# Gathers and grams take turns: waits between GpSimd and TensorE, and rests of GpSimd, in a recommendation tower

## The chip, the cores and the metric

The kernel runs on one core of one Trainium2 chip. The metric is the device time of an execution in microseconds (us); lower is better.

## The reference

For each of 2048 samples, 32 embedding tables give one row of 128 numbers each, by the sample's ids. The 32 rows are multiplied with one another, the upper triangle of these products (496 numbers) and 16 dense numbers go through three dense layers:

```python
e = jnp.stack([tbl_0[ids[:, 0]], ..., tbl_31[ids[:, 31]]], axis=1)      # [2048, 32, 128]
dot_products = jnp.einsum('bfd,bgd->bfg', e, e)
iu, ju = jnp.triu_indices(32, k=1)
z = dot_products[:, iu, ju]                                             # [2048, 496]
h = jnp.concatenate([z, dense_ctx], axis=1)                             # [2048, 512]
h = jnp.maximum(h @ W_top1 + b_top1, 0.0)                               # 512
h = jnp.maximum(h @ W_top2 + b_top2, 0.0)                               # 256
y = h @ W_top3                                                          # 1
```

All of it is float32.

## The kernel before

The samples are cut into 16 tiles of 128, and two tiles t = 0, 1 make a pair; there are eight pairs, numbered 0 to 7 (`last`). Twelve of the tables with 1000 rows are held on chip: their rows are picked by matmuls with one-hot matrices (`select`, L295; six units of two tables for each pair, 32 matmuls a unit). VectorE makes the one-hot matrices (`compare`, L665) from ids that SyncE loads. The rows of the other 20 tables are gathered from memory: for each tile GpSimd issues 20 indirect DMAs of 128 rows each into `gathered` (L262), in five chunks of four. So a pair has ten chunks, 0 to 9: 0 to 4 belong to tile 0 and 5 to 9 to tile 1. `gathered` has room for one pair only. A gather's semaphore `chunk_in[t][c]` says that it has landed.

TensorE transposes each chunk (`turn`, L268) and with that raises `chunk_turned`. GpSimd waits for `chunk_turned` of the same chunk of the pair before (L258) ahead of the four gathers of a chunk; that is its only wait in the steady state. ScalarE moves the turned chunk into `rows_T` (`move_chunk`) and raises `chunk_moved`; it does the same for the selected rows (`move_unit`).

When all rows of a tile stand in `rows_T`, TensorE multiplies each sample's 32 rows with themselves. That is the gram: `gram_doubles` (L322) for tile 0, two samples a matmul, and `gram_singles` (L332) for tile 1, one sample a matmul. Both end with a raise of `gram_done`, so `gram_done` is 2p + 1 after the first gram of pair p and 2p + 2 after its second. VectorE then transposes the products out of PSUM (`turn_doubles`, `turn_singles`), merges them and adds the dense numbers; TensorE transposes them once more (`turn_pairs`) and does the three layers (L367, L375, L356) for the pair before.

Each engine runs its own program in the order in which it is written; semaphores alone tie the programs together. The order on TensorE for pair p, in words: chunk 0, unit 2, chunk 1, the products of tile 0 of pair p - 1, unit 3, chunks 2 and 3, unit 4, the products of tile 1 of pair p - 1, chunk 4, unit 5, chunk 5, layer 1 of pair p - 1, first gram, chunks 6 and 7, unit 0 of pair p + 1, chunks 8 and 9, unit 1 of pair p + 1, layer 2 of pair p - 1, second gram, layer 3. The first pair and the last have orders of their own: in the first the tables are loaded and split between the units, and in the last the layers are done tile by tile.

Of the kernel before, what the change touches and what calls it, by code (L numbers as in the profile page):

```python
# [11 lines left out]
P = 128  # L12
# [10 lines left out]
CHUNK = 4  # L23
CHUNKS = [(c, min(CHUNK, N_GATH - c)) for c in range(0, N_GATH, CHUNK)]
NC = len(CHUNKS)
PAIR = 2 * P
Q = P // 4
UNITS = N_SEL // 2
UNIT_SLOTS = 2
HALF_SLOTS = 3  # L30
RAW_SLOTS = 4

# [32 lines left out]
def dlrm_tower(nc, dense, ids, ids_selected, tables_selected, tables_gathered,  # L65
# [4 lines left out]
    last = n_pairs - 1  # L70
# [4 lines left out]
    with ExitStack() as ctx:  # L75
        def sb(name, shape, dt=F32):
            return ctx.enter_context(nc.sbuf_tensor(name, shape, dt))
# [4 lines left out]
        def sem(name):  # L82
            return ctx.enter_context(nc.semaphore(name))
# [7 lines left out]

        onehot = sb("onehot", [P, HALF_SLOTS, K_HALF, 2, PAIR], F32R)
        id_rows = sb("id_rows", [P, UNIT_SLOTS, 2, PAIR], I32)
        tile_ids = sb("tile_ids", [P, n_tiles, N_GATH], I32)
# [9 lines left out]
        b1_sb, b2_sb, w3_sb = vectors[:, 0:K2], vectors[:, K2:K2 + K3], vectors[:, K2 + K3:]  # L104
        x0 = sb("x0", [P, K1, PAIR])
        x1 = sb("x1", [P, K2, PAIR])

        x2 = x0[:, 0:K3, :]
        y_sb = x1[:, 0, 0:2 * Q].rearrange("p (t s) -> p t s", t=2)
# [44 lines left out]
        chunk_in = [[sem(f"chunk_in{b}_{c}") for c in range(NC)] for b in range(2)]  # L154
# [5 lines left out]
        chunk_turned = sem("chunk_turned")  # L160
        chunk_moved = sem("chunk_moved")
        gram_done = sem("gram_done")
        gram_read = sem("gram_read")
        pairs_merged = sem("pairs_merged")
        pairs_ready = sem("pairs_ready")
# [16 lines left out]
        def at(i, o, per_pair, more=0):  # L182

            return i * per_pair + (o * per_pair + more)
# [10 lines left out]
        @block.sync  # L195
        def _(sp):
            def load_id_rows(i, o, u):

                slot = u % UNIT_SLOTS
                if u >= UNIT_SLOTS:  # L200
                    sp.wait_ge(onehot_ready, at(i, o, 2 * UNITS, 2 * (u - UNIT_SLOTS + 1)))
                elif not known_first(i, o):
                    sp.wait_ge(onehot_ready, at(i, o - 1, 2 * UNITS, 2 * (u + UNITS - UNIT_SLOTS + 1)))
                rows = ids_selected[2 * u:2 * u + 2, bass.ds(at(i, o, PAIR), PAIR)]
                sp.dma_start(id_rows[:, slot, :, :], rows.unsqueeze(0).broadcast_to([P, 2, PAIR])
                             ).then_inc(id_row_in[slot], 16)

            def load_table(f):

                if f >= RAW_SLOTS:  # L210
                    sp.wait_ge(table_ready, f - RAW_SLOTS + 1)
                sp.dma_start(raw(f)[0:SEL_P16, :], tables_selected[f, 0:SEL_P16, :]).then_inc(table_in[f], 16)
                sp.dma_start(raw(f)[SEL_P16:SEL_P, :], tables_selected[f, SEL_P16:SEL_P, :]
                             ).then_inc(table_in[f], 16)

            sp.dma_start(row_no[:, :], row_numbers).then_inc(row_no_in, 16)
            load_id_rows(0, 0, 0)
            load_table(0)
            load_table(1)
            load_id_rows(0, 0, 1)  # L220
            load_table(2)
            sp.dma_start(ident[:, :], identity).then_inc(ident_in, 16)
            load_table(3)
            for u in range(2, UNITS):

                load_table(2 * u)
                load_id_rows(0, 0, u)
                load_table(2 * u + 1)
            sp.dma_start(mask[:, :, :], upper_mask).then_inc(consts_in, 16)
            for q in range(4):  # L230

                sp.dma_start(dense_sb[32 * q:32 * q + 32, :, :],
                             dense.rearrange("(t s q) k -> q s t k", s=P // 4, q=4)[q]).then_inc(consts_in, 16)
            load_id_rows(0, 1, 0)
            load_id_rows(0, 1, 1)
            for src, dst in ((w1.rearrange("(k p) n -> p k n", p=P), w1_sb[:, :, :]),
                             (w2.rearrange("(k p) n -> p k n", p=P), w2_sb[:, :, :]),
                             (w3, w3_sb[:, :]), (b1, b1_sb[:, :]), (b2, b2_sb[:, :])):
                sp.dma_start(dst, src).then_inc(weights_in, 16)
            for u in range(2, UNITS):  # L240
                load_id_rows(0, 1, u)
            with sp.Fori(0, n_pairs - 2) as i:
                for u in range(UNITS):
                    load_id_rows(i, 2, u)
            sp.wait_ge(out_stored, n_pairs * 16)

        @block.gpsimd
        def _(pool):
            for p in range(n_pairs):
                for t in range(2):  # L250
                    if p == 0 and t == 0:
                        pool.wait_ge(first_ids_in, 16)
                    elif p == 0:
                        pool.wait_ge(tile_ids_in, 16)
                    for c, (first, n) in enumerate(CHUNKS):
                        if p > 0:

                            pool.wait_ge(chunk_turned, 2 * NC * (p - 1) + NC * t + c + 1)  # L258
                        pool.nop(nofuse=True)
                        for g in range(first, first + n):  # L260
                            slot_id = tile_ids[:, 2 * p + t, g:g + 1]
                            nc.gpsimd.indirect_dma_start(  # L262
                                gathered[:, t, g, :], None, tables_gathered[g],
                                bass.IndirectOffsetOnAxis(ap=slot_id, axis=0)).then_inc(chunk_in[t][c], 16)

        @block.tensor
        def _(pe):
# [47 lines left out]
            def gram_waits(i, o, t):  # L315
                pe.wait_ge(chunk_moved, at(i, o, 2 * NC, NC * (t + 1)))
                pe.wait_ge(sel_moved, at(i, o, UNITS, UNITS))
                if not (known_first(i, o) and t == 0):

                    pe.wait_ge(gram_read, at(i, o, 2, t))  # L320

            def gram_doubles(t):  # L322


                for s in range(P // 4):
                    for j in range(2):
                        rows = rows_T[:, t, 4 * s + 2 * j:4 * s + 2 * j + 2, :].rearrange("p a g -> p (a g)")
                        last_op = nc.tensor.matmul(gram_ps[64 * j:64 * j + 64, 64 * s:64 * s + 64], rows, rows,  # L328
                                                   start=True, stop=True)
                last_op.then_inc(gram_done, 1)  # L330

            def gram_singles(t, half):  # L332

                for s in range(half * P // 8, (half + 1) * P // 8):
                    for j in range(4):
                        rows = rows_T[:, t, 4 * s + j, :]
                        last_op = nc.tensor.matmul(singles()[32 * j:32 * j + 32, s, :], rows, rows,  # L337
                                                   start=True, stop=True)
                if half == 1:
                    last_op.then_inc(gram_done, 1)  # L340
# [38 lines left out]
            def to_first_gram(i, o):  # L379


                turn(i, o, 0)
                select(i, o, 2)
                turn(i, o, 1)
                pe.wait_ge(chunk_moved, at(i, o, 2 * NC, 1))
                turn_pairs(i, o - 1, 0, pairs_bank[0])
                select(i, o, 3)
                turn(i, o, 2)
                turn(i, o, 3)
                select(i, o, 4)  # L390
                pe.wait_ge(chunk_moved, at(i, o, 2 * NC, 3))
                turn_pairs(i, o - 1, 1, pairs_bank[1])
                turn(i, o, 4)
                select(i, o, 5)
                turn(i, o, 5)
                for m in range(2):

                    pe.wait_ge(chunk_moved, at(i, o, 2 * NC, 5 + m))
                    layer1(i, o - 1, m)
                gram_waits(i, o, 0)  # L400
                gram_doubles(0)
                turn(i, o, 6)
                turn(i, o, 7)
# [18 lines left out]
            with pe.Fori(0, n_pairs - 2) as i:  # L422
                to_first_gram(i, 1)
                select(i, 2, 0)
                turn(i, 1, 8)
                turn(i, 1, 9)
                select(i, 2, 1)

                pe.wait_ge(chunk_moved, at(i, 1, 2 * NC, 9))
                layer2(i, 0)  # L430
                gram_waits(i, 1, 1)
                gram_singles(1, 0)
                gram_singles(1, 1)

                layer3(i, 0)
# [228 lines left out]
        def _(dve):  # L664
            def compare(i, o, u, halves=(0, 1)):  # L665
                slot = u % UNIT_SLOTS
                dve.wait_ge(id_row_in[slot], at(i, o, 16 * UNITS // UNIT_SLOTS, 16 * (u // UNIT_SLOTS + 1)))
                for h in halves:
                    if not (known_first(i, o) and 2 * u + h < HALF_SLOTS):

# [139 lines left out]
```

## Time and profile before

| what | value |
|---|---|
| timed runs | 434.58, 430.58, 432.86 us; median 432.86 us |
| span of the profiled execution | 624.6 us |
| TensorE matmul busy, of the span | 455.0 us, 73% |
| VectorE busy | 305.0 us, 49% |
| GpSimd busy | 308.8 us, 49% |
| ScalarE busy | 122.1 us, 20% |
| mean granted clock of TensorE | 0.828 of full speed |

The median is of three executions without a profile. For the profiled execution only its span is listed, from the first instruction to the last, and no time of its own beside it. It is much longer than the timed ones, so its durations have to be read stretch by stretch.

### The profile page before, as it was taken

The numbers are of one execution on the slowest core, as the hardware profiler recorded it, in microseconds if no ns is written. First come the engines' busy times: TensorE is split into PE (matmuls) and PEld (weight loads), VectorE is DVE, ScalarE is ACT, GpSimd is POOL, SyncE is SP. The second block draws the span as 40 slices with busy tenths as digits, with TensorE's granted clock in tenths as the row PEclk, the third lists the DMA queues.
The fourth block names the chain that finished last, engine by engine and source line by source line (L and its number), as shares of the span: only waits on it lengthen the run. The fifth ranks groups of instructions, "written<-read, shape, count | busy, mean of one in ns | idle before, by whom it ended". The sixth has DMA issues, their size and how long they took to land.

```text
span 624.6 us, 13452 instructions
## 1 busy us (share of the span) xinstructions
PE 455.0 (73%) x5568; PEld 400.8 (64%) x5568; DVE 305.0 (49%) x856; ACT 122.1 (20%) x217; POOL 308.8 (49%) x324
## 2 busy tenths in 40 slices
PE   0634574877976869679694958769596877949997
PEld 0623473776774749558593858749494767929987
DVE  3532763755462535636642654627434456617232
ACT  2111331012210212112210213103120122103332
POOL 6775765346563454726647274635647265450000
PEclk9855875879795879969697888959798796958999
DMA  7941955123331222212222133212312134121000
GB/s 163 241 104 43 195 87 151 39 54 77 71 55 41 50 60 67 64 39 75 62 43 71 39 77 69 55 39 59 75 46 67 38 80 71 35 58 35 1 3 2
DMA packets 31377, 42.15 MB, mean 67 GB/s; under 512 B 11164, under 2 KB 24220, under 8 KB 31352
## 3 DMA queue, kind: packets, MB, share of 16 engines
q1 hardware_dynamic: 18936, 20.64, 16.3%
q0 software_dynamic: 10240, 20.99, 12.9%
q10 hardware_dynamic: 2176, 0.17, 0.3%
q8 instruction: 17, 0.28, 0.2%
q14 instruction: 8, 0.07, 0.0%
HBM read 41.77 MB, written 0.01 MB: 67 GB/s over the span
## 4 chain that ended last, share of the span: by engine, by line
PE 68%; issue 19%; another core or an unknown queue 6%; DVE 3%; DMA 2%; ACT 1%; SPq 0%; ACTq 0%; DVEq 0%
PE sel_ps L309 32%; PE work_ps L375 9%; PE work_ps L367 8%; PE work_ps L291 6%; PE gram_ps L328 6%; PE gram_ps L337 4%; DVE onehot L675 2%; PE work_ps L346 1%; DMA pairs<-tables_selected 1%; DMA id_rows<-ids_selected 1%; DVE table_lo L709 1%; PE work_ps L452 1%; ACT rows_T L511 0%; PE work_ps L356 0%
## 5 line engine op out<-in xcount | busy, mean ns | idle before, releaser
L262 POOL DMA_INDIRECT gathered<-table,tile_ids x320 | 308.6, 965 | 248.7 <-PE work_ps L291 117.9
L675 DVE TENSOR_SCALAR onehot<-id_rows,row_no 128x256 fp32r<-128x256 int32 x768 | 229.9, 375 | 199.3 <-remote 161.1
L309 PE MATMUL sel_ps<-onehot,table_hi 125*128 125x256 f32 x768 | 212.1, 309 | 53.0 <-issue 34.9
L309 PE MATMUL sel_ps<-onehot,table_lo 125*128 125x256 f32 x768 | 207.9, 303 | 37.9 <-issue 37.8
L309 PEld LDWEIGHTS sel_ps<-onehot,table_hi 125*128 125x128 f32 x768 | 161.1, 210 | 60.6 <-issue 43.2
L309 PEld LDWEIGHTS sel_ps<-onehot,table_lo 125*128 125x128 f32 x768 | 161.2, 210 | 38.5 <-issue 38.5
L686 DVE STREAM_TRANSPOSE pairs<-gram_ps 32x1024 f32<-32x1024 f32 x32 | 39.9, 1246 | 80.2 <-PE gram_ps L328 79.8
L375 PE MATMUL work_ps<-x,w_sb 128*128 128x256 f32 x112 | 54.4, 597 | 32.9 <-issue 31.8
L520 ACT ACTIVATE rows_T<-sel_ps 128x512 f32<-128x512 f32 x48 | 30.4, 636 | 219.5 <-remote 117.5
L511 ACT ACTIVATE rows_T<-work_ps 128x512 f32<-128x512 f32 x80 | 46.6, 603 | 113.7 <-PE work_ps L291 80.0
L375 PEld LDWEIGHTS work_ps<-x,w_sb 128*128 128x128 f32 x112 | 31.9, 288 | 56.9 <-issue 52.6
L291 PE MATMUL work_ps<-ident,gathered 128*128 128x128 f32 x320 | 51.6, 290 | 20.4 <-issue 10.0
L291 PEld LDWEIGHTS work_ps<-ident,gathered 128*128 128x128 f32 x320 | 38.5, 148 | 25.7 <-issue 24.9
L367 PE MATMUL work_ps<-x,w_sb 128*128 128x256 f32 x224 | 51.8, 391 | 0.0
L367 PEld LDWEIGHTS work_ps<-x,w_sb 128*128 128x128 f32 x224 | 44.1, 200 | 6.1
L328 PE MATMUL gram_ps<-rows_T 128*64 128x64 f32 x1024 | 37.7, 235 | 10.0 <-issue 5.9
L328 PEld LDWEIGHTS gram_ps<-rows_T 128*64 128x64 f32 x1024 | 35.1, 148 | 14.0 <-issue 13.9
L337 PEld LDWEIGHTS gram_ps<-rows_T 128*32 128x32 f32 x2048 | 21.1, 117 | 14.6 <-issue 13.7
L337 PE MATMUL gram_ps<-rows_T 128*32 128x32 f32 x2048 | 22.9, 206 | 9.7 <-issue 9.3
L546 ACT ACTIVATE x<-work_ps,vectors 128x256 f32<-128x256 f32 x14 | 5.9, 470 | 90.0 <-PE work_ps L375 90.0
L693 DVE STREAM_TRANSPOSE pairs<-gram_ps 128x1024 f32<-128x1024 f32 x8 | 10.0, 1251 | 24.0 <-PE gram_ps L337 24.0
L538 ACT ACTIVATE x<-work_ps,vectors 128x256 f32<-128x256 f32 x28 | 11.7, 470 | 41.7 <-PE work_ps L367 19.3
(40 smaller groups left out, 112.5 us busy)
## 6 DMA issues: line engine op xcount, KB each, us to landing
id_rows<-ids_selected SPq DMA_DIRECT2D x48, 256.0 KB
gathered<-table,tile_ids POOLq DMA_INDIRECT x320
pairs<-tables_selected SPq DMA_DIRECT2D x6, 448.0 KB
x<-tables_selected SPq DMA_DIRECT2D x6, 448.0 KB
w_sb<-w SPq DMA_DIRECT2D x1, 1024.0 KB
w_sb<-w SPq DMA_DIRECT2D x1, 512.0 KB
pairs<-tables_selected SPq DMA_DIRECT2D x6, 52.0 KB
x<-tables_selected SPq DMA_DIRECT2D x6, 52.0 KB
```

The source lines that it names most:

```text
L262: nc.gpsimd.indirect_dma_start(gathered[:, t, g, :], None, tables_gathered[g], bass.IndirectOffsetOnAxis(ap=slot_id, axis=0)).then_inc(chu ...
L291: last_op = nc.tensor.transpose(work_ps[:, chunk_bank[cc] if bank is None else bank, g, :], gathered[:, t, first + g, :], ident[:, :])
L309: last_op = nc.tensor.matmul(sel_ps[:, u % 2, e, :], part[0:SEL_P, 2 * u + e, k, :], onehot[0:SEL_P, (2 * u + h) % HALF_SLOTS, kk, e, :], ...
L328: last_op = nc.tensor.matmul(gram_ps[64 * j:64 * j + 64, 64 * s:64 * s + 64], rows, rows, start=True, stop=True)
L337: last_op = nc.tensor.matmul(singles()[32 * j:32 * j + 32, s, :], rows, rows, start=True, stop=True)
L367: last_op = nc.tensor.matmul(layer_ps(m, n), w1_sb[:, k, first:first + P], x0[:, k, :], start=(k == 0), stop=(k == K1 - 1))
L375: last_op = nc.tensor.matmul(layer_ps(0, n), w2_sb[:, k, n * P:(n + 1) * P], x1[:, k, :], start=(k == 0), stop=(k == K2 - 1))
L511: nc.scalar.activation(rows_T[:, t, :, N_SEL + first:N_SEL + first + n], work_ps[:, chunk_bank[cc] if bank is None else bank, 0:n, :].rear ...
L520: nc.scalar.activation(rows_T[:, :, :, 2 * u:2 * u + 2].rearrange("p t s e -> p (t s) e"), sel_ps[:, u % 2, :, :].rearrange("p e s -> p s ...
L538: last_op = nc.scalar.activation(x1[:, n, :], layer_ps(m, n % 2), ACT.Relu, bias=b1_sb[:, n:n + 1])
L675: last_op = nc.vector.tensor_scalar(onehot[:, (2 * u + h) % HALF_SLOTS, kk, e, :], id_rows[:, slot, e, :], row_no[:, k:k + 1], None, ALU.i ...
L686: last_op = nc.vector.transpose(pairs[quadrant, 0, :, :], doubles()[quadrant, :, q % 2, :].rearrange("p s g -> p g s"))
```

## The change

GpSimd gets two new kinds of stops, and TensorE two waits.

Turns: in pairs 1 to 6, GpSimd issues chunk 9 (`GRAM0_AHEAD`) only after the first gram of that pair; in pairs 2 to 7 it issues chunk 3 (`GRAM1_AHEAD`) only after the second gram of the pair before. TensorE in turn starts the first gram of pairs 1 to 7 only when chunk 8 of that pair has landed, and the second gram of pairs 1 to 6 only when chunk 2 of the next pair has landed.

Rests: after four of the 40 gathers of a pair (numbers 3, 17, 23 and 29, counted through both tiles), except in tile 0 of the first pair, GpSimd waits until that gather has landed and then clears a small tile `spare` of 128 x 8 numbers four times, with a wait for each clear.

```diff
+REST_CLEARS = 4
+REST_AFTER = (3, 17, 23, 29)
+GRAM0_AHEAD = 9
+GRAM1_AHEAD = 3
...
+        spare = sb("spare", [P, 8])
...
+        spare_cleared = sem("spare_cleared")
...
         @block.gpsimd
         def _(pool):
+            cleared = 0
+
+            def pause(p, t, c, n):
+
+                nonlocal cleared
+                pool.wait_ge(chunk_in[t][c], 16 * (CHUNKS[c][1] * p + n))
+                for _ in range(REST_CLEARS):
+                    nc.gpsimd.memset(spare[:, :], 0.0).then_inc(spare_cleared, 1)
+                    cleared += 1
+                    pool.wait_ge(spare_cleared, cleared)
+
             for p in range(n_pairs):
...
                         if p > 0:
 
                             pool.wait_ge(chunk_turned, 2 * NC * (p - 1) + NC * t + c + 1)
+                        if 0 < p < last and NC * t + c == GRAM0_AHEAD:
+
+                            pool.wait_ge(gram_done, 2 * p + 1)
+                        elif 1 < p and NC * t + c == GRAM1_AHEAD:
+
+                            pool.wait_ge(gram_done, 2 * p)
                         pool.nop(nofuse=True)
                         for g in range(first, first + n):
                             slot_id = tile_ids[:, 2 * p + t, g:g + 1]
                             nc.gpsimd.indirect_dma_start(
                                 gathered[:, t, g, :], None, tables_gathered[g],
                                 bass.IndirectOffsetOnAxis(ap=slot_id, axis=0)).then_inc(chunk_in[t][c], 16)
+                            if p + t > 0 and 20 * t + g in REST_AFTER:
+                                pause(p, t, c, g - first + 1)
...
                 gram_waits(i, o, 0)
+                pe.wait_ge(chunk_in[1][GRAM0_AHEAD - 1 - NC], at(i, o, 16 * CHUNK, 16 * CHUNK))
                 gram_doubles(0)
...
                 gram_waits(i, 1, 1)
+                pe.wait_ge(chunk_in[0][GRAM1_AHEAD - 1], at(i, 2, 16 * CHUNK, 16 * CHUNK))
                 gram_singles(1, 0)
                 gram_singles(1, 1)
```

## Rows read from the trace of the kernel before

**Rows 1.** The page: span, busy time of the engines, the chain by engine.

```profile
span 624.6 us, 13452 instructions
...
PE 455.0 (73%) x5568; PEld 400.8 (64%) x5568; DVE 305.0 (49%) x856; ACT 122.1 (20%) x217; POOL 308.8 (49%) x324
...
PE 68%; issue 19%; another core or an unknown queue 6%; DVE 3%; DMA 2%; ACT 1%; SPq 0%; ACTq 0%; DVEq 0%
```

**Rows 2.** Timeline, TensorE: start, duration, instructions, idle time before; layer 2 twice.

```profile
409.36 0.78 PE L375 MATMUL work_ps<-x,w_sb 128*128 128x256 f32 x1 [0.64 <-issue]
410.77 0.58 PE L375 MATMUL work_ps<-x,w_sb 128*128 128x256 f32 x1 [0.63 <-issue]
...
599.47 3.72 PE L375 MATMUL work_ps<-x,w_sb 128*128 128x256 f32 x16 [0.25 <-ACT rows_T L511]
```

**Rows 3.** Stretches of one pair: busy time of each engine, clock, DMA share, GB/s.

```profile
352.40:424.10 71.70, 55.04 (x690) 48.13 (x689) 36.55 (x105) 13.31 (x26) 37.96 (x41) 0.83 0.24 59
...
568.10:624.60 56.50, 52.10 (x766) 48.47 (x760) 21.39 (x56) 18.50 (x39) 0.00 (x0) 1.00 0.03 7
...
568.10:599.22 31.12, 31.07 (x334) 29.45 (x328) 13.31 (x44) 10.70 (x20) 0.00 (x0) 1.00 0.04 10
```

**Rows 4.** The line of the gathers: duration in ns, shortest, median and longest.

```profile
L262 POOL DMA_INDIRECT gathered<-table,tile_ids x320: 938/944/1958, 3.5 to 556.8; - x160
```

**Rows 5.** Timeline, GpSimd: a gather after a wait, two in a row.

```profile
352.38 0.94 POOL L262 DMA_INDIRECT gathered<-table,tile_ids  x1 [9.80 <-PE work_ps L291]
...
411.19 0.94 POOL L262 DMA_INDIRECT gathered<-table,tile_ids  x1 [0.30 <-issue]
412.44 0.94 POOL L262 DMA_INDIRECT gathered<-table,tile_ids  x1 [0.30 <-issue]
```

**Rows 6.** Waits of GpSimd over the span: us in total, times, longest.

```profile
POOL gathered L262 <- PE work_ps L291: 117.9, 17, 14.1
POOL gathered L262 <- issue: 88.8, 288, 0.7
POOL gathered L262 <- remote: 38.9, 14, 4.9
POOL gathered L262 <- DMA tile_ids<-ids: 3.1, 1, 3.1
```

**Rows 7.** Timeline, TensorE: the last turned chunk of the kernel.

```profile
604.70 0.63 PE L291 MATMUL work_ps<-ident,gathered 128*128 128x128 f32 x4
```

**Rows 8.** The chain in order of time: a selection without gathers beside it.

```profile
573.74 3.83 PE sel_ps L309 x32
```

**Rows 9.** Stretches of three grams (second, second, first), with the granted clock.

```profile
419.93:422.29 2.36, 2.36 (x269) 2.36 (x272) 0.87 (x4) 0.84 (x2) 0.00 (x0) 0.99 0.32 78
564.83:567.90 3.07, 3.07 (x269) 3.07 (x272) 0.45 (x2) 0.84 (x2) 0.00 (x0) 0.69 0.51 65
594.24:598.19 3.95, 3.95 (x130) 3.88 (x130) 0.00 (x0) 0.84 (x2) 0.00 (x0) 1.00 0.02 4
```

**Rows 10.** Stretches after the gather of 412.44 us: DMA share and GB/s stand last.

```profile
413.50:413.75 0.25, 0.11 (x1) 0.00 (x0) 0.00 (x0) 0.00 (x0) 0.00 (x0) 0.50 0.00 0
...
414.00:414.25 0.25, 0.22 (x1) 0.00 (x0) 0.00 (x0) 0.00 (x0) 0.00 (x0) 0.50 0.60 180
414.25:414.50 0.25, 0.00 (x0) 0.17 (x1) 0.00 (x0) 0.00 (x0) 0.00 (x0) 0.50 0.29 82
414.50:414.75 0.25, 0.00 (x0) 0.11 (x1) 0.00 (x0) 0.00 (x0) 0.00 (x0) 0.50 0.00 0
```

**Rows 11.** Timelines: a memset on GpSimd; a VectorE instruction that waits for VectorE.

```profile
0.26 0.10 POOL L800 MEMSET const-float32-0.0<- 128x1 f32 x1 [0.26 <-issue]
...
400.51 0.32 DVE L704 COPY pairs<-dense_sb 128x16 f32 x1 [0.15 <-DVE pairs L700]
```

**Rows 12.** Timeline, TensorE: chunk 0 of pair 4 turned.

```profile
350.95 0.65 PE L291 MATMUL work_ps<-ident,gathered 128*128 128x128 f32 x4 [0.15 <-issue]
```

## Prediction before the run

> **What bounds the kernel now.** I read the page's head first and set it against the timed runs. The profiled execution has a span of 624.6 us [rows 1]; the timed median is 432.86 us. The profiled run is therefore 192 us longer than the thing to be predicted, and the first question is which of its waits belong to the profiled run alone. The chain of the page puts 19% on "issue", time in which TensorE waited for nothing shown [rows 1]: 119 us. In the timeline such waits lie inside runs of gathers: two matmuls of layer 2 start 1.4 us apart there [rows 2], where the whole of layer 2, 16 matmuls, takes 3.72 us once the gathers are over [rows 2]. The table of stretches says the same of a whole pair of tiles: 71.7 us with gathers at a mean clock of 0.83, and 56.5 us, end of the kernel included, at 1.00 without [rows 3].
>
> Then GpSimd, whose program is the object of the change. Each gather takes 938 to 944 ns in all but a few of 320 records [rows 4], and the next follows 0.30 us later [rows 5], so a slot is 1.25 us, 50 us for the 40 of a pair. In the profiled run GpSimd also waits 117.9 us for TensorE and 38.9 us for a releaser that isn't shown [rows 6]. Take those two away and what is left is its own work: 308.8 us busy [rows 1], 88.8 us of gaps and 3.1 us for the first ids [rows 6], together 400.7 us. Behind the last gather come its landing, 1.1 us (below), and what TensorE does from the last turned chunk to the end, 624.6 - 604.7 = 19.9 us [rows 1, 7]. Sum 421.7 us. That is 11 us under the median, which also holds what lies around the span. With the 156.8 us of waits it would be 578 us, so nearly all of them are absent from a timed run.
>
> TensorE alone needs less per pair: from the first turned chunk to the eighth 31.1 us at full clock without gathers [rows 3]; then two more selections at 3.83 us [rows 8], two more turns at 0.5 us, layer 2 with 3.72 us [rows 2], the second gram with 2.36 us [rows 9] and half a microsecond of layer 3: some 46 us against 50. So I hold that the timed kernel runs at GpSimd's pace, with TensorE close behind. That is inferred: the profiled run itself is bound by TensorE.
>
> **The change, part by part.** It removes no instruction. It adds 30 rests on GpSimd (two in the first pair, four in each of seven others), six waits of GpSimd for the first gram (pairs 1 to 6) and six for the second (pairs 2 to 7), and the opposite waits on TensorE ahead of both grams. Behind a waiting GpSimd stand all later gathers, and for those TensorE's turns wait; behind a waiting TensorE stand the gram and the whole of its program, hence VectorE's transposes of the gram and ScalarE's moves. SyncE's loads aren't moved.
>
> *A landing.* A gather that ended at 413.38 us [rows 5] moved its data between 414.00 and 414.50 us, with the DMA idle before and after [rows 10]. I take 1.1 us from its end to its semaphore.
>
> *A rest.* GpSimd waits for the gather it has just issued (1.1 us), does four memsets, each waiting for the one before it, and goes on. A memset of that kind takes 0.10 us [rows 11]. What the wait between them costs on GpSimd no row shows. The nearest row is VectorE's: 0.15 us between an instruction and the next that waits for its semaphore [rows 11]. How long GpSimd takes to go on after a wait is to be seen once: the transposes of chunk 0 end at 350.95 + 0.65 = 351.60 us [rows 12], the gather that they release starts at 352.38 [rows 5], 0.78 us, of which 0.30 is the usual gap. So a rest is 1.1 + 4 x 0.25 + 0.48 = 2.6 us. The ends: 1.1 + 4 x 0.10 = 1.5 us where the chain is free, and 1.1 + 4 x 0.78 + 0.48 = 4.7 us where each memset starts as late as that gather. I take 2.6, since a memset is nearer to VectorE's row than to an indirect DMA. Times 30: 78 us (45 to 141). Nothing on GpSimd hides it, because GpSimd has nothing else to do; below nothing it can't go.
>
> *A turn ahead of the first gram.* GpSimd stops after chunk 8, waits for its landing (1.1), for the gram (3.95 at full clock [rows 9]) and for its own start (0.48): 5.5 us. TensorE is ready well before: from the second gram to the first it has some 27 us of work, GpSimd 24 slots and three rests, 38 us. So it has stood still some 10 us and may begin at the lower clock. For the second gram that has a price: 3.07 us where the granted clock averaged 0.69, against 2.36 at 0.99 [rows 9], a factor of 1.3. With part of that on the first gram I take 6.2 us. *Ahead of the second gram*, with 16 slots and a rest (23 us) against TensorE's 14: 1.1 + 2.36 + 0.48 = 3.9 us, or 4.6 at the lower clock. Six of each: 65 us (56 to 70).
>
> The Trainium skill, "TensorE: Matmul & The Clock Gate", section "HAM oscillation — how this bites in real kernels", warns of such a build: an engine that stands still between bursts starts each burst at the lower clock. It speaks against putting the waits right ahead of the grams. By it the two turns cost 65 us, without it 56.
>
> *The end.* In the last pair the first gram now starts only when chunk 8 has landed. From its start (594.24 [rows 9]) to the last turned chunk (604.70 [rows 7]) were 10.5 us; four slots of chunk 9 take 5.0. So the end moves out by 5.5 us (0 at the least).
>
> *What comes back.* If gathers slow TensorE in a timed run as they do in the profiled one, that is returned, but TensorE's time is now covered by GpSimd's longer cycle, so I count nothing. The Trainium skill, "SBUF — State Buffer", section "Who interferes with whom", states that a DMA never contends with a compute engine. By that rule taking turns has nothing to give TensorE at all. The profiled rows [rows 2] show TensorE slowed beside gathers, whatever the cause; the sum is the same by either.
>
> The sum: 78 + 65 + 5.5 = 148.5 us. Against the profiled run's own span without its waits, 421.7 us, that is 570 us; with the 11 us that the median has above it kept, **581 us**. A pair takes 50 + 4 x 2.6 + 10.8 = 71 us. The bounds: 421.7 + 45 + 56 = 523 us, and 432.9 + 141 + 70 + 5.5 = 649 us.
>
> **The rivals.**
>
> A, faster. What bounds the timed kernel is TensorE, held up by bursts of gathers, and the turns and rests remove that. For it: 119 us of waits without a releaser [rows 1]. Against it: GpSimd's new cycle is 40 slots + 21.2 us, and it must fit into the old pair, (432.9 - 56.5) / 7 = 53.8 us [rows 3]; that asks for a slot under 0.81 us in a timed run, and for the full gain, at TensorE's 46 us, under 0.63. The shortest of 320 records is 0.938 without the gap [rows 4]. The gain would be up to 7 x 7.8 us = 55; as the first pair also waits for its tables, I take 22: 411 us.
>
> B, slower but less. The 0.30 us between gathers is of the profiled run only. GpSimd's own work shrinks by 88.8 us [rows 6], the kernel before is then bound by TensorE, and the changed one still by GpSimd: 581 - 89 = 492 us.
>
> C, slower still. A memset's wait costs as much as a gather's start, 0.78 us: 581 + 63 = 644 us.
>
> D, it changes nothing: turns and rests fall into time in which GpSimd waits anyhow. In the profiled run that is nearly exact, 156.8 us of waits [rows 6] for 148.5 us of additions. For the timed run it needs those waits to exist there, which the floor of 421.7 us leaves 11 us for. 433 us.
>
> **How the numbers follow.** The forecast itself 0.70, with its own range 523 to 649; B 0.10, C 0.08, A 0.07, D 0.05. The range runs from 490 (B taken in) to 645 us (up to C); outside lie A and D, 0.12, and some 0.05 at the ends. A measurement tells about 1% here, the three runs before spread by 0.5% either way. Faster by over 1%: A, 0.07. Within 1%: D, 0.05. Slower: 0.88.
>
> **What the changed profile would show.** 120 memsets on GpSimd in 30 groups, some 2.6 us from the end of one gather to the start of the next there. GpSimd's waits for turned chunks gone, and waits for the two grams in their place. TensorE waiting for gathers ahead of each gram, some 10 us. Runs of six or eight gathers, and in them fewer of TensorE's waits without a releaser. A pair of about 71 us, and a span near the timed median instead of 192 us above it, since both are then GpSimd's pace. The prediction is wrong if GpSimd still waits for turned chunks, if the slot is shorter in timed runs, or if a rest is far from 2.6 us.

## The result and the profile after

The changed kernel takes 639.58 us (median of four runs, 638.56 to 640.47) against 433.0 us before: a ratio of 1.479 (1.4737 to 1.4842), 206.6 us slower. Predicted were 581 us. Ratios and measured times leave disturbed, slower executions out; the profile ahead of the prediction came from such a one, and so did those of the runs with repeated grams and with half the dummies below.

A second profile of the kernel before, in an execution of 431.92 us, shows what the timed runs look like. Its page (busy time of TensorE and GpSimd; busy tenths and granted clock in 40 slices), GpSimd's waits (us in total, times, longest) and three rows of its timelines (layer 2 and a second gram on TensorE, GpSimd's last gather), against [rows 1], [rows 6], [rows 2] and [rows 9]:

```profile
span 430.0 us, 13452 instructions
PE 386.0 (90%) x5568; PEld 361.2 (84%) x5568; DVE 312.6 (73%) x856; ACT 121.1 (28%) x217; POOL 307.4 (71%) x324
...
POOL 5777777777777777777777777777777777777700
PEclk9999989999998999999999999999999999999999
```

```profile
POOL gathered L262 <- issue: 96.0, 315, 0.3
POOL gathered L262 <- DMA tile_ids<-ids: 3.1, 1, 3.1
POOL gathered L262 <- PE work_ps L291: 1.2, 4, 0.3
```

```profile
266.03 3.62 PE L375 MATMUL work_ps<-x,w_sb 128*128 128x256 f32 x16
269.57 3.84 PE L337 MATMUL gram_ps<-rows_T 128*32 128x32 f32 x256
...
407.00 0.94 POOL L262 DMA_INDIRECT gathered<-table,tile_ids  x1 [0.30 <-issue]
```

GpSimd issues gathers without a break: 315 gaps of 0.30 us, and 1.2 us of waits for TensorE instead of 117.9. The same page and the same waits of the changed kernel:

```profile
span 636.6 us, 13580 instructions
...
PE 405.5 (64%) x5568; PEld 381.5 (60%) x5568; DVE 299.3 (47%) x856; ACT 123.2 (19%) x217; POOL 336.8 (53%) x444
...
POOL 6736666645356363654537736456364463636610
PEclk9988899687897788978887878697787978889789
...
L262 POOL MEMSET spare<- 128x8 f32 x120 | 28.4, 237 | 80.2 <-DMA gathered<-table,tile_ids 75.0
```

```profile
POOL gathered L285 <- issue: 170.3, 288, 8.9
POOL spare L262 <- DMA gathered<-table,tile_ids: 75.0, 30, 7.1
POOL gathered L285 <- POOL spare L262: 15.2, 29, 0.8
...
POOL gathered L285 <- PE work_ps L316: 1.1, 2, 0.8
```

The gathers are now at L285, the clears at L262. GpSimd still hardly waits for turned chunks (1.1 us). New are 75.0 us of waits for 30 landings, 28.4 us of clears, and a longest "issue" gap of 8.9 us: the waits for a gram stand under that name, twelve of them. GpSimd's timeline of pair 4 and its neighbours, against [rows 5] (a row of x4 is the four clears of a rest; in brackets the idle time before it):

```profile
333.76 4.68 POOL L262 MEMSET spare<- 128x8 f32 x4 [3.05 <-DMA gathered<-table,tile_ids]
...
349.31 3.13 POOL L285 DMA_INDIRECT gathered<-table,tile_ids  x1 [0.80 <-POOL spare L262]
...
360.28 0.59 POOL L262 MEMSET spare<- 128x8 f32 x4 [1.60 <-DMA gathered<-table,tile_ids]
361.14 0.95 POOL L285 DMA_INDIRECT gathered<-table,tile_ids  x1 [0.27 <-POOL spare L262]
...
367.38 0.94 POOL L285 DMA_INDIRECT gathered<-table,tile_ids  x1 [0.30 <-issue]
376.37 0.94 POOL L285 DMA_INDIRECT gathered<-table,tile_ids  x1 [8.05 <-issue]
...
400.70 0.94 POOL L285 DMA_INDIRECT gathered<-table,tile_ids  x1 [0.30 <-issue]
407.62 0.94 POOL L285 DMA_INDIRECT gathered<-table,tile_ids  x1 [5.97 <-issue]
...
454.96 0.94 POOL L285 DMA_INDIRECT gathered<-table,tile_ids  x1 [7.94 <-issue]
...
606.02 0.94 POOL L285 DMA_INDIRECT gathered<-table,tile_ids  x1 [0.30 <-issue]
```

TensorE's timeline beside it (second and first grams, the last first gram, the last turned chunk), against [rows 7, 9]:

```profile
319.12 3.59 PE L362 MATMUL gram_ps<-rows_T 128*32 128x32 f32 x256 [11.48 <-DMA gathered<-table,tile_ids]
...
369.99 5.62 PE L353 MATMUL gram_ps<-rows_T 128*64 128x64 f32 x128 [13.44 <-DMA gathered<-table,tile_ids]
...
403.19 3.64 PE L362 MATMUL gram_ps<-rows_T 128*32 128x32 f32 x256 [12.62 <-DMA gathered<-table,tile_ids]
...
448.64 5.55 PE L353 MATMUL gram_ps<-rows_T 128*64 128x64 f32 x128 [12.81 <-DMA gathered<-table,tile_ids]
...
603.55 6.51 PE L353 MATMUL gram_ps<-rows_T 128*64 128x64 f32 x128 [12.18 <-DMA gathered<-table,tile_ids]
...
616.56 0.63 PE L316 MATMUL work_ps<-ident,gathered 128*128 128x128 f32 x4
```

One turn can be read off: the gather of 367.38 ends at 368.32; the gram starts at 369.99 (landing, 1.67) and takes 5.62; GpSimd goes on 0.76 later. That is the 8.05 us in brackets. The second turn is 1.55 + 3.64 + 0.79 from 401.64 to 407.62. Table of stretches of the changed kernel (length, busy time of TensorE, its weight loads, VectorE, ScalarE and GpSimd, granted clock, DMA share, GB/s): the pair, against [rows 3]; two grams, against [rows 9]; two landings and two groups of clears; then what follows a gather's end in steps of 0.25 us, against [rows 10]:

```profile
369.99:448.64 78.65, 49.55 (x688) 46.73 (x689) 35.23 (x105) 13.73 (x25) 42.62 (x56) 0.83 0.22 53
...
403.19:406.83 3.64, 3.64 (x267) 3.64 (x270) 0.00 (x0) 0.00 (x0) 0.00 (x0) 0.50 0.00 0
369.99:375.61 5.62, 5.62 (x129) 5.55 (x130) 0.00 (x0) 0.00 (x0) 0.00 (x0) 0.67 0.00 0
...
330.70:333.76 3.06, 3.06 (x28) 3.06 (x28) 3.06 (x13) 1.37 (x3) 0.01 (x1) 1.00 0.37 96
358.68:360.28 1.60, 0.00 (x0) 0.00 (x0) 0.00 (x0) 0.00 (x0) 0.00 (x1) 0.93 0.15 41
...
333.76:338.44 4.68, 3.73 (x32) 3.49 (x30) 4.15 (x16) 1.58 (x3) 4.51 (x4) 1.00 0.37 56
360.28:360.87 0.59, 0.00 (x0) 0.00 (x0) 0.00 (x0) 0.00 (x0) 0.42 (x4) 0.50 0.00 0
...
359.43:359.68 0.25, 0.00 (x0) 0.00 (x0) 0.00 (x0) 0.00 (x0) 0.00 (x0) 1.00 0.65 180
359.68:359.93 0.25, 0.00 (x0) 0.00 (x0) 0.00 (x0) 0.00 (x0) 0.00 (x0) 1.00 0.06 17
359.93:360.18 0.25, 0.00 (x0) 0.00 (x0) 0.00 (x0) 0.00 (x0) 0.00 (x0) 0.74 0.00 0
```

So the 206.6 us fall into three places. The last column is summed over all rests and turns of the timeline; of "going on" and of each turn the usual gap of 0.30 us is taken off. GpSimd's waits list 29 of the 30 goings on, 15.2 us in all; the thirtieth, 0.8 us, stands there under TensorE.

| where | predicted | in the changed kernel's profile |
|---|---|---|
| 30 landings in rests | 33 us | 75.0 us |
| 30 x 4 clears with their waits | 30 us | 28.4 busy + 80.2 - 75.0 between them = 33.6 us |
| GpSimd's going on after a rest | 14.4 us | 15.2 + 0.8 - 9.0 = 7.0 us |
| six turns ahead of a first gram | 6 x 6.2 | 6 x 7.9 us |
| six turns ahead of a second gram | 6 x 4.6 | 6 x 5.9 us |
| the end, from the last gather's end | 5.5 us | (636.6 - 606.96) - (430.0 - 407.94) = 7.6 us |
| sum | 148.5 us | 206 us |

### The profile page after: what moved, and what is told of

The parts are those of the page before. It is cut to its first block and busy times, and to the rows that moved or that the text cites. A ratio compares the mean times of both kernels' runs of the same rounds, so it can differ in the third digit from the quotient of the medians.

```text
span 636.6 us, 13580 instructions
## 1 busy us (share of the span) xinstructions
PE 405.5 (64%) x5568; PEld 381.5 (60%) x5568; DVE 299.3 (47%) x856; ACT 123.2 (19%) x217; POOL 336.8 (53%) x444
## 5 line engine op out<-in xcount | busy, mean ns | idle before, releaser
L285 POOL DMA_INDIRECT gathered<-table,tile_ids x320 | 308.2, 963 | 189.7 <-issue 170.3
L334 PE MATMUL sel_ps<-onehot,table_hi 125*128 125x256 f32 x768 | 196.3, 294 | 23.0 <-DVE table_lo L736 22.2
L334 PE MATMUL sel_ps<-onehot,table_lo 125*128 125x256 f32 x768 | 191.7, 288 | 0.0
L334 PEld LDWEIGHTS sel_ps<-onehot,table_hi 125*128 125x128 f32 x768 | 151.3, 197 | 24.7 <-DVE table_lo L736 22.8
L334 PEld LDWEIGHTS sel_ps<-onehot,table_lo 125*128 125x128 f32 x768 | 151.4, 197 | 0.0
L353 PE MATMUL gram_ps<-rows_T 128*64 128x64 f32 x1024 | 47.3, 280 | 90.9 <-DMA gathered<-table,tile_ids 90.9
L353 PEld LDWEIGHTS gram_ps<-rows_T 128*64 128x64 f32 x1024 | 46.4, 195 | 93.8 <-issue 93.8
L262 POOL MEMSET spare<- 128x8 f32 x120 | 28.4, 237 | 80.2 <-DMA gathered<-table,tile_ids 75.0
L392 PE MATMUL work_ps<-x,w_sb 128*128 128x256 f32 x224 | 49.5, 379 | 0.0
L392 PEld LDWEIGHTS work_ps<-x,w_sb 128*128 128x128 f32 x224 | 42.0, 190 | 5.4
L400 PE MATMUL work_ps<-x,w_sb 128*128 128x256 f32 x112 | 25.4, 380 | 0.2 <-ACT rows_T L538 0.2
L400 PEld LDWEIGHTS work_ps<-x,w_sb 128*128 128x128 f32 x112 | 20.7, 190 | 3.1 <-ACT rows_T L538 0.5
L565 ACT ACTIVATE x<-work_ps,vectors 128x256 f32<-128x256 f32 x28 | 11.7, 469 | 38.3 <-PE work_ps L392 38.3
```

The costliest lines, as they stand in the source:

```text
L262: nc.gpsimd.memset(spare[:, :], 0.0).then_inc(spare_cleared, 1)
L285: nc.gpsimd.indirect_dma_start(gathered[:, t, g, :], None, tables_gathered[g], bass.IndirectOffsetOnAxis(ap=slot_id, axis=0)).then_inc(chu ...
L334: last_op = nc.tensor.matmul(sel_ps[:, u % 2, e, :], part[0:SEL_P, 2 * u + e, k, :], onehot[0:SEL_P, (2 * u + h) % HALF_SLOTS, kk, e, :], ...
L392: last_op = nc.tensor.matmul(layer_ps(m, n), w1_sb[:, k, first:first + P], x0[:, k, :], start=(k == 0), stop=(k == K1 - 1))
L400: last_op = nc.tensor.matmul(layer_ps(0, n), w2_sb[:, k, n * P:(n + 1) * P], x1[:, k, :], start=(k == 0), stop=(k == K2 - 1))
```

## The experiments

Each is timed against the kernel before on the same chip; "changed" below is the changed kernel, 639.58 us.

**The kernel before, once more.** No edit.

> The kernel before, once more, to see how its profiled execution stands to its timed ones. Theory (GpSimd's pace): GpSimd's own program takes 401 us in the profile too, so an execution without the waits for TensorE takes 433 us; the span of 625 us belongs to the execution that is profiled, and it comes again: 433 us timed beside a span of about 625. Rival (two states of the kernel): the span of 625 us is a state into which any execution can fall; then this time the profile may show about 431, or a timed run about 627.

Measured: 432.2 us, ratio 0.9993 (0.9908 to 1.0078). Its page and waits stand above. The forecast's base holds: the timed kernel runs at GpSimd's pace, the 0.30 us gap is in it, and 156.8 us of waits are not. Why the first profiled execution was 190 us longer no run told.

**Turns without rests.**

```diff
-REST_AFTER = (3, 17, 23, 29)
+REST_AFTER = ()
```

> The change with its turns and without the rests. Theory (GpSimd's pace): the 30 rests cost what the changed profile shows for them, 75.0 us of landings, 28.4 us of clears, 5.2 us between clears and 15.2 us up to the next gather, less 30 usual gaps of 0.30: 115 us; 639.6 - 115 = 525 us. Rival (bursts hold up TensorE, and the rests keep that away): without the rests the bursts of 16 and 24 gathers slow TensorE between the grams, and the time falls by less than half of that, to 580 us or more.

Measured: 522.54 us, ratio 1.2087 (1.2007 to 1.2167): +90 us, the 82.6 of the twelve turns and the 7.6 of the end.

**Rests without turns.**

```diff
-                        if 0 < p < last and NC * t + c == GRAM0_AHEAD:
+                        if False:
...
-                        elif 1 < p and NC * t + c == GRAM1_AHEAD:
+                        elif False:
...
-                pe.wait_ge(chunk_in[1][GRAM0_AHEAD - 1 - NC], at(i, o, 16 * CHUNK, 16 * CHUNK))
...
-                pe.wait_ge(chunk_in[0][GRAM1_AHEAD - 1], at(i, 2, 16 * CHUNK, 16 * CHUNK))
```

> The change with its rests and without the turns on either engine. Theory: the 12 turns cost GpSimd 7.7 and 5.7 us each above a usual gap, 80 us, and the end of the kernel is 9 us longer by them; 639.6 - 89 = 550 us, which is also 433 + 115. Rival (rests fall into waiting time that GpSimd has anyhow): 433 to 470 us.

Measured: 543.37 us, ratio 1.2564 (1.2424 to 1.2703): +111 us, with some 6 us of uncertainty either way. The two parts add up as far as that tells: 90 + 111 = 201 of 206.6. Neither gives the other anything back that shows.

**Clears alone.** The kernel before, with the four chained clears after each chunk of pairs 1 to 7: 70 pauses, no wait for a landing, no turns.

```diff
+                        if p > 0:
+                            pause(p, t, c, n)
...
```

> The kernel before with four chained clears ahead of each of the 70 chunks of pairs 1 to 7, without waits for landings and without turns: work that GpSimd alone has, and that no other engine waits for otherwise. Theory (the timed kernel before runs at GpSimd's pace): all of it shows, 70 x (1.1 us of clears + about 0.2) = 91 us, 524 us. Rival (it runs at TensorE's pace, GpSimd has time to spare): up to some 7 us of a pair are free, so at most 40 us show, 433 to 473 us.

Measured: 533.66 us, ratio 1.2324 (1.2234 to 1.2414): +101 us, 1.45 us a pause. Time put on GpSimd away from all landings and grams comes out in full, so GpSimd's is the pace. The forecast had 4 x 0.25 + 0.48 = 1.48 for clears and going on; in this profile they take 1.24 us a pause, and longer issues of the gathers (315.9 us in all against 307.2) make up most of the rest.

**The rests without their wait for the landing.** The rest of the change stays.

```diff
-                pool.wait_ge(chunk_in[t][c], 16 * (CHUNKS[c][1] * p + n))
```

> The change, but in a rest GpSimd only does its four clears and doesn't wait for the landing of the gather it has just issued. Theory (the landing is the part of a rest that the prediction sized too small): the 75.0 us of landings in the changed profile go, 640 - 75 = 565 us. Rival (clears and landings overlap, the clears wait for the same thing): the clears grow by what the landings lose, 600 us or more.

Measured: 564.59 us, ratio 1.3074 (1.3017 to 1.3131): 75.0 us less than the changed kernel, whose profile charges 75.0 us to the 30 landings. That the two agree to the tenth is partly luck: in this run's profile the clears with what lies between them take 8.2 us less as well, and the gathers' issues and the turns 5.2 and 1.7 us more. The landing is the largest row of the table.

**Who makes landings and clears long? VectorE with one comparison in eight.**

```diff
-                    for kk in range(K_HALF):
+                    for kk in range(K_HALF if known_first(i, o) else 1):
...
-                        for e in range(2):
+                        for e in range(2 if known_first(i, o) else 1):
```

> The change, with seven of each eight comparisons of VectorE left out after the first pair (the one-hot matrices keep old values, so the selected rows are not the reference's); TensorE's work stays. In the changed profile the eight rests in which VectorE stood still show a landing of 1.5 us and 0.59 us of clears, those in which it worked up to 4.0 and 4.7 us. Theory (VectorE's comparisons hold GpSimd up in the landings and the clears): 28 rests fall from a mean of 3.8 to about 2.1 us, 640 - 49 = 591 us. Rival (the long landings come from other DMA traffic, and stand beside VectorE's work by chance): 635 to 640 us.

Measured: 613.65 us, ratio 1.4162 (1.4088 to 1.4236). It falls by 26 us, half of what I expected. In its profile the clears and what lies between them take 19.4 us instead of 33.6, and the landings 63.2 instead of 75.0: together 26.0. GpSimd's timeline of it shows both: clears at 0.6 to 0.7, and a landing still at 2.38.

```profile
372.79 0.60 POOL L262 MEMSET spare<- 128x8 f32 x4 [2.38 <-DMA gathered<-table,tile_ids]
398.75 0.69 POOL L262 MEMSET spare<- 128x8 f32 x4 [1.56 <-DMA gathered<-table,tile_ids]
```

So VectorE makes the clears long. Most of what the landings take over 1.5 us isn't VectorE's. Whether the 11.8 us that they lose here are, was not separated: SyncE loads ids when the comparisons before are done, so this edit moves its loads too.

**The control: the kernel before with the same comparisons left out.** The same edit as above, in the kernel before.

> The kernel before with the same comparisons left out (the selected rows are not the reference's), as a control. Theory (GpSimd's pace, and VectorE delays landings but not the issue of gathers): 430 to 433 us. Rival (VectorE's comparisons also slow the kernel before, by TensorE's waits for them or by longer gathers): under 425 us.

Measured: 432.47 us, ratio 0.9997 (0.9974 to 1.002). VectorE's comparisons cost the kernel before nothing; its weight in the run above comes only through the rests.

**Short loads of the ids.**

```diff
...
+                else:
+                    rows = ids_selected[2 * u:2 * u + 2, bass.ds(at(i, o, PAIR), 8)]
+                    sp.dma_start(id_rows[:, slot, :, 0:8], rows.unsqueeze(0).broadcast_to([P, 2, 8])
...
```

> The change, with SyncE's id loads cut from 256 to 8 columns after the first pair (VectorE then compares with old ids, so the selected rows are not the reference's); VectorE's work stays whole. In the changed profile the long landings carry 93 to 105 GB/s, the short ones 42, and an id load is in flight in each long one looked at. Theory (a landing is long where it shares the DMA with an id load): the landings of 28 rests fall from a mean of 2.35 to about 1.55 us, the clears stay near 1.1, 640 - 23 = 617 us. Rival (VectorE's comparisons make them long): 635 to 642 us.

Measured: 656.83 us, ratio 1.5222 (1.5151 to 1.5292). The total went the other way, and both of my numbers were wrong. The part in question did what it should: landings 58.6 us instead of 75.0, and nearly all at 1.6 to 2.0 us. But VectorE, which now waits for ids three times instead of twelve, compares in longer runs, and GpSimd's clears and gathers beside it grow by 25.4 and 7.6 us. The timeline and the stretch (columns as above) of one of the longest groups of clears:

```profile
340.03 6.04 POOL L267 MEMSET spare<- 128x8 f32 x4 [1.98 <-DMA gathered<-table,tile_ids]
```

```profile
340.03:346.07 6.04, 4.79 (x41) 4.54 (x39) 6.04 (x24) 2.87 (x5) 5.87 (x4) 1.00 0.02 1
```

VectorE is busy for all of 6.04 us and the DMA moves 1 GB/s: four clears in 6.04 us, though nothing shares the DMA. Where VectorE is idle, they take 0.59 us in this run too.

**One side of the turns.** GpSimd keeps its waits for the grams and its rests; TensorE's two waits go.

```diff
-                pe.wait_ge(chunk_in[1][GRAM0_AHEAD - 1 - NC], at(i, o, 16 * CHUNK, 16 * CHUNK))
...
-                pe.wait_ge(chunk_in[0][GRAM1_AHEAD - 1], at(i, 2, 16 * CHUNK, 16 * CHUNK))
```

> The change without TensorE's two waits for landings; GpSimd keeps its rests and its waits for the grams. Theory (a turn costs because TensorE's gram waits for the landing and GpSimd for the gram, one after the other): TensorE has done each gram some 7 us before GpSimd comes to ask, so GpSimd's waits cost nothing, and the time is that of the rests alone, 548 to 555 us. Rival (GpSimd's own waits for the grams cost by themselves, whatever TensorE does): over 590 us.

Measured: 545.12 us, ratio 1.2662 (1.2589 to 1.2735), the same as rests without turns (543.37) within the intervals. GpSimd's twelve waits cost nothing that shows as long as TensorE doesn't wait in turn: its gram is then long done. The two waits together put landing and gram on GpSimd's path. TensorE's two waits alone were not run.

**Is the gram slow because TensorE stood still? Real grams ahead of the waits.** The same gram is repeated, twice ahead of the first and three times ahead of the second; `False` leaves out its raise of `gram_done`.

```diff
+                gram_doubles(0, False)
+                gram_doubles(0, False)
...
+                for _ in range(3):
+                    gram_singles(1, 0)
+                    gram_singles(1, 1, False)
...
```

> The change, with TensorE doing the same gram twice more ahead of its wait for chunk 8, and three times more ahead of its wait for chunk 2, in time in which it stands still otherwise; the results are the same. Theory (the grams run longer because TensorE comes out of a wait at the lower clock): the first gram falls from about 5.6 to 4.0 us seven times, the second from about 3.4 to 2.4 us six times, 640 - 18 = 622 us, with a higher granted clock in the grams. Rival (the clock has nothing to do with the length of the turns): 638 to 642 us.

Measured: 710.76 us, ratio 1.6418 (1.6281 to 1.6556). Inconclusive: the repeated second grams stand still within themselves (idle "issue" gaps of up to 2.3 us), and their load ends after the landing.

**Dummy matmuls ahead of the waits.** 48 and 42 of 256 columns, into PSUM that the gram overwrites.

```diff
+                for r in range(48):
+                    nc.tensor.matmul(gram_ps[:, 0:PAIR], w1_sb[:, r % K1, 0:P], x0[:, r % K1, :], start=True, stop=True)
...
```

> The change, with TensorE kept at work ahead of its two waits by 48 and 42 matmuls of 256 columns into the place that the gram overwrites right after; the results are the same. It replaces the repeated grams, which turned out slower than the wait that they were to fill. Theory (the grams run longer because TensorE comes out of a wait of 12 us at the lower clock): the first gram falls from 5.8 to about 4.0 us, the second from 3.6 to 2.4, 640 - 20 = 620 us. Rival (their length in a turn comes from something else): 636 to 642 us.

Measured: 741.48 us, ratio 1.7139 (1.7085 to 1.7192). I had mis-sized the dummies: each is two instructions in the trace, and 48 take 20.88 us, more than the wait of 13. The total therefore says nothing. The first gram does: in TensorE's timeline and in the stretch with the clock (column before the last two) it is back at 3.95 us. The second grams took 4.5 to 5.5 us, as TensorE stood still for 2.0 to 2.6 us within each; what for, the trace doesn't show.

```profile
306.45 20.88 PE L427 MATMUL gram_ps<-x,w_sb 128*128 128x256 f32 x96
327.26 3.95 PE L353 MATMUL gram_ps<-rows_T 128*64 128x64 f32 x128
```

```profile
327.26:331.20 3.94, 3.94 (x130) 3.87 (x130) 0.00 (x0) 0.00 (x0) 0.00 (x0) 1.00 0.00 0
```

**Half as many.** 24 and 20.

> The changed kernel with half as many dummy matmuls ahead of TensorE's two waits as in the run before (24 and 20 instead of 48 and 42; at 0.44 us each, 18.29 us for 42, some 10.5 and 8.7 us, less than the waits of 13.0 and 11.9 us). In the run with 48 and 42 each first gram took 3.95 us at a granted clock of 1.00; in the changed kernel one took 5.62 us at 0.67. Theory: the gram is slow in a turn only because TensorE stood still ahead of it, and the dummies end before the landing. Then six first grams in series lose up to 1.7 us each and six second ones some 0.9 (3.5 against 2.6): 640 - 10 - 5 = 625 us. If the 2.5 us that are left of the wait are enough for the clock to fall again, or if the gram's length isn't in series with GpSimd: 638 to 642 us. Above 650 would mean that the dummies still end after the landing in many pairs.

Measured: 640.14 us (634.15 to 642.76), ratio 1.4774 (1.4684 to 1.4863): no gain that can be measured where 15 us were expected. TensorE's timeline shows first grams in two groups, and one second gram, and GpSimd's the turn that the gram at 455.87 belongs to:

```profile
374.08 5.50 PE L353 MATMUL gram_ps<-rows_T 128*64 128x64 f32 x128 [2.97 <-DMA gathered<-table,tile_ids]
...
455.87 3.95 PE L353 MATMUL gram_ps<-rows_T 128*64 128x64 f32 x128 [0.31 <-DMA gathered<-table,tile_ids]
...
569.60 2.36 PE L362 MATMUL gram_ps<-rows_T 128*32 128x32 f32 x256 [0.77 <-DMA gathered<-table,tile_ids]
```

```profile
460.59 0.94 POOL L285 DMA_INDIRECT gathered<-table,tile_ids  x1 [6.32 <-issue]
```

Where the dummies reach to within 0.31 us of the gram, it takes 3.95 us and the turn 6.32; the changed kernel's has 5.55 us of gram in 7.94 of turn (the one that ends at 454.96). Where 2.97 us are left, it takes 5.50. So the first gram's length is in series with GpSimd, one to one, and the standstill sets it. Only some turns were shortened. The profiled execution, whose span is 645.3 us, shows where their gain went: the turns take 76.3 us instead of 82.6, the landings 69.9 instead of 75.0 and the end 26.9 instead of 29.6, but the clears with what lies between them take 49.2 instead of 33.6 and the gathers' issues 315.2 instead of 308.2. That the other executions lost it the same way was not tested.

## Why the prediction was right in its mechanism and wrong in size

*What bounds the kernel.* Right. The floor of 421.7 us lacked gaps that the waits had swallowed (96.0 + 1.2 against 88.8), 1.1 us at the end and 1.9 us around the span (431.92 - 430.0).

*The landing.* This is the step that failed: "I take 1.1 us from its end to its semaphore". I took the end of the data for the semaphore. The last rows of the stretches show the difference: the gather ends at 358.68, nearly all data is through by 359.68 and the last by 359.93, 1.0 to 1.25 us after it, but GpSimd goes on at 360.28. With nothing beside it a landing is 1.51 to 1.60 us, and on average over the 30 rests it is 2.50; the longest, 7.15 us, lies in the first pair, where the DMA moved 207 GB/s. The Trainium skill, "DMA: Bandwidth & Descriptors", section "Anatomy of one DMA — SWDGE (gpsimd) path", says that the semaphore waits for a receipt of the last byte, and puts some 2.0 us of fixed cost on each such DMA. The trace has 2.4 us at the least, 0.94 of issue and 1.5 of landing. The rest of the 2.50 comes from what shares the DMA: with an id load beside it 3.06 us at 96 GB/s, without 1.60 at 41, and with short id loads nearly all fall to 1.6 to 2.0. That is +42 us of the 58 that were missing.

*Clears and going on.* Nearly right in sum, 1.48 us forecast against 1.35 here and 1.24 in the run with 70 pauses. But the mean hides a factor of eight: four clears take 0.59 us where VectorE is idle, and up to 4.68 beside its comparisons. A busy VectorE alone doesn't do it: fifteen groups beside unbroken comparisons took 0.82 to 1.08 us, and only four took 2.5 to 4.7. In each of these four the first clear is the long one, 2.06 to 4.20 us, and it ends 0.05 us after VectorE's run of comparisons. The longest one, the run beside it, and the stretch of a short group:

```profile
333.76 4.20 POOL L262 MEMSET spare<- 128x8 f32 x1 [3.05 <-DMA gathered<-table,tile_ids]
332.84 5.06 DVE L702 TENSOR_SCALAR onehot<-id_rows,row_no 128x256 fp32r<-128x256 int32 x19
...
418.14:419.02 0.88, 0.88 (x10) 0.88 (x9) 0.88 (x5) 0.18 (x1) 0.71 (x4) 1.00 0.00 0
```

What decides between short and long no run told. The Trainium skill, "SBUF — State Buffer", section "Who interferes with whom", has a lock on a port pair that VectorE and GpSimd share, counts `tensor_scalar`, the operation of these comparisons, among those that can take it under conditions on their operands, and has the other engine wait for the whole instruction. Whether these comparisons meet the conditions no run shows. The rows agree that GpSimd waits for VectorE; in length they differ, 4.20 us for one clear against 0.27 from one comparison to the next, and the measurement decides. Rival C, a costly chain of semaphores, fell; that its 644 us lie near the result is chance.

*The turns.* Right as a mechanism, 12 turns 82.6 us against 65. Half a microsecond of each is the landing again; the rest is the gram. For the first gram I had put part of it at the lower clock; it is nearly all there: 5.62 us at 0.67, 5.8 in the mean of the six, against 3.95 at 1.00 [rows 9]. With TensorE kept busy up to the wait it is back at 3.95. For the second gram the cause is not shown. It takes 3.64 us at 0.50, and I set it against 2.36 us at 0.99 [rows 9], which is of the first profile. In the second profile of the kernel before, at a mean clock of 0.992, the second grams of pairs 2 to 6 take 3.78 to 3.98 us (the one of 269.57 is shown) with five gaps of some 0.25 us inside each, whose cause the trace doesn't name. So in a turn most second grams are no longer than in the timed kernel before; with the dummies one of the twelve, that of 569.60, took 2.36 us. The warning that I quoted from the Trainium skill, "TensorE: Matmul & The Clock Gate", section "HAM oscillation — how this bites in real kernels", was worth 9 us in my sum. The rows agree for the first grams, 6 x (5.8 - 3.95) = 11 us; for the second ones no run shows a price against the kernel before.

*The end.* 7.6 us against 5.5: the last first gram starts behind the landing, and takes 6.51 us instead of 3.95 [rows 9].

*What comes back.* Nothing, as forecast. Rival A fell: without rests or turns TensorE is 90% busy and its waits beside gathers, from which that rival drew its case, are not there in the second profile (5.6 us of "issue" ahead of the second gram's matmuls is the largest). I had set those slowed rows [rows 2] against the rule of the Trainium skill, "SBUF — State Buffer", section "Who interferes with whom", that a DMA never contends with a compute engine. They were of the first profile only: in the second the 16 matmuls of layer 2 take 3.62 us beside gathers, and the rows agree with the rule. Rivals B (no 0.30 us gap) and D (the additions fall into waits) fell with the same profile.

What the changed profile was to show came in kind: 120 clears in 30 groups, waits for grams on GpSimd, 11 to 14 us of waiting on TensorE (10 forecast), a pair of 78.65 us (71 forecast). But a rest took (75.0 + 33.6 + 7.0) / 30 = 3.85 us, and "a rest is far from 2.6 us" was one of the prediction's own signs of being wrong. That the result lies inside the range is partly luck: the range ends at 645 us for rival C, and the 649 us of the forecast's own bounds come from slow clears, while the time went into landings.

No version beats the kernel before. GpSimd has no idle time to rest in, and no run shows TensorE gaining from quiet: each part of the change alone is a loss.

## What to carry to other kernels

On an engine that sets the pace, a wait costs its whole length; before one is added, ask in which engine's spare time it lies. Two waits that face each other put both engines' work in series, where GpSimd's alone cost nothing here. And a profile whose span is far from the timed median has to be split into what the timed runs can hold and what they can't, before anything in it is costed.

## What had not been expected of the hardware

- A clear of 128 x 8 numbers took 0.10 us at the least and 4.2 us at the most, and a gather's issue 0.94 and 3.13 us: the long ones beside VectorE's comparisons. In the changed kernel each clear of over 2 us ended 0.05 us after VectorE's run of comparisons, while most groups of four beside such a run took 0.82 to 1.08 us.
- A gather's semaphore let GpSimd go on 1.5 us after the end of its issue where nothing else used the DMA, though its data was through after 1.0 to 1.25; with 256 KB id loads beside it, up to 4.0.
- Taking load from the DMA made the kernel slower (656.83 us), since VectorE paused less often for ids and held GpSimd up instead.
- After a standstill of 12 to 14 us a first gram took 5.4 to 6.5 us, after one of 2.97 us 5.50, after 0.31 us 3.95.
- A second gram, 256 matmuls, took 3.78 to 3.98 us in the timed kernel before at full clock, with gaps inside that nothing in the trace explains, and in most turns 3.64 us or less at the lower clock.
